# Attention heads normalised in transposed layout, with the output transposes removed, in a Macaron block of FFN, attention and FFN

## The edit

Attention: the value matrix now alternates value columns with columns of ones, so a weighted sum has a value row and a sum row side by side on the partitions, in opposite order for even and odd groups of four heads. Three SBUF-to-SBUF transfers per pair of groups bring the odd group's values into the free rows of the even group and all sums into a tile of the same layout. VectorE then takes the reciprocal of the 128x256 tile of sums and multiplies the 128x256 tile of values, once per pair. The result is the transposed operand of the output product, so both kinds of transposes and the copies behind them go; the rows of Wo are loaded in the matching order. The output product is spread over the steps of the next batch in eighths (one chunk of one half of the tokens each); in the last batch some follow in the same batch.

FFN: jobs 2 and 3 get gather buffers of their own, so that four gathers are issued without a wait for a turn; in the first FFN the load of the last expert group waits for them. The load of the query weights moves behind the last scatter of the first FFN, and shared-expert products move: number 4 ahead of the jobs in both, 5 behind them in both, 7 behind the first turns of the attention or to the end.

```diff
+        xg_first = turns2[:, SHARED // P * DIM:].rearrange("p (c d) -> p c d", d=DIM)
...
-        rec = view("att", [P, QT, 4])
...
-        vv = view("att", [P, BATCH, QT, 32])
...
+        vv = view("att", [P, BATCH, QT, 2 * HD + 2])
...
-        attn = [view("att", [P, QT, DIM]) for _ in range(2)]
-        xa = attn[::-1]
...
+        xa = [a.rearrange("p c t -> p (c t)").rearrange("p (t d) -> p t d", t=QT) for a in aT[::-1]]
...
-        aT = (aT0, xaT0.rearrange("p c t -> p (c t)")[:, 0:KC * P].rearrange("p (c q) -> p c q", c=KC))
...
         def at_bank(b, t):
-            return PS_O if b + 1 == BATCH and t == 1 else PS_A
...
 
                 for e in range(0, E, EG):
+                    if e + EG == E:
+                        for j in range(4):
+                            nc.sync.wait_ge(sem(f"xg0_{j}"), 16)
...
-            if f == 0:
-                jobs = nc.sync.to_reg(2 * rest + 5)
-                nc.sync.wait_ge(sem("gu0"), jobs)
-                nc.sync.dma_start(wq, wqkv_in[:, 0:DIM].rearrange("(c p) n -> p c n", p=P)).then_inc(sem("wqkv_in"), 16)
...
+            if f == 0:
+                nc.sync.dma_start(wq, wqkv_in[:, 0:DIM].rearrange("(c p) n -> p c n", p=P)).then_inc(sem("wqkv_in"), 16)
...
-                nc.sync.dma_start(wo, wo_in.rearrange("(c p) n -> p c n", p=P)).then_inc(sem("wo_in"), 16)
+                for g in range(2):
+                    nc.sync.dma_start(wo[g::2], wo_in.rearrange("(c g p) n -> g p c n", g=2, p=P // 2)[g]).then_inc(sem("wo_in"), 16)
...
+            def sums_of_even(p):
+
+                sp.wait_ge(sem("oT"), 2 * p + 1)
+                sp.dma_start(sums[0::2, p % 2], even[1::2, p % 2]).then_inc(sem(f"even_sums{p % 2}"), 16)
+
+            def odd_in(p):
+
+                sp.wait_ge(sem("oT"), 2 * p + 2)
+                sp.dma_start(sums[1::2, p % 2], odd[0::2]).then_inc(sem(f"odd_in{p % 2}"), 16)
+                sp.wait_ge(sem(f"even_sums{p % 2}"), 16 * (p // 2 + 1))
+                sp.dma_start(even[1::2, p % 2], odd[1::2]).then_inc(sem(f"odd_in{p % 2}"), 16)
+
             for b in range(BATCH):
+                sums_of_even(4 * b)
+                odd_in(4 * b)
+                sums_of_even(4 * b + 1)
                 if b + 2 < BATCH:
                     q_rows(b + 2, 0, HEADS // 2)
+                odd_in(4 * b + 1)
                 if b + 1 < BATCH:
                     m_rows(b + 1, 0)
+                sums_of_even(4 * b + 2)
+                odd_in(4 * b + 2)
+                sums_of_even(4 * b + 3)
                 if b + 2 < BATCH:
                     q_rows(b + 2, HEADS // 2, HEADS)
+                odd_in(4 * b + 3)
...
-                if j >= 2:
-                    pool.wait_ge(sem(f"xgt{f}"), j - 1)
-                pool.indirect_dma_start(xg[:, j % 2, :], None, xn_dram,
-                                        bass.IndirectOffsetOnAxis(ap=listu[:, j:j + 1], axis=0)).then_inc(sem(f"xg{f}_{j % 2}"), 16)
+                if j >= 4:
+                    pool.wait_ge(sem(f"xgt{f}"), j - 3 if j < 6 else j - 1)
+                place, n = (xg_first[:, j - 2, :], j) if j in (2, 3) else (xg[:, j % 2, :], j % 2)
+                pool.indirect_dma_start(place, None, xn_dram,
+                                        bass.IndirectOffsetOnAxis(ap=listu[:, j:j + 1], axis=0)).then_inc(sem(f"xg{f}_{n}"), 16)
...
             def outputs(n):
 
+                p = n // 2
                 act.wait_ge(sem("pv"), n + 1)
-                if n >= 1:
-                    act.wait_ge(sem("ot"), n)
-                act.copy(oT[:], ps[:, PS_O, 0:SEQ]).then_inc(sem("oT"), 1)
-
-            def turned(b, t):
-                act.wait_ge(sem("a_at"), QT * b + t + 1)
-                act.copy(aT[t].rearrange("p c q -> p (c q)"), ps[:, at_bank(b, t), :]).then_inc(sem("a_aT"), 1)
+                if n % 2 == 0:
+                    if p >= 2:
+                        act.wait_ge(sem("normed"), p - 1)
+                    act.copy(even[:, p % 2], ps[:, PS_O, 0:SEQ]).then_inc(sem("oT"), 1)
+                else:
+                    if p >= 1:
+                        act.wait_ge(sem(f"odd_in{(p - 1) % 2}"), 32 * ((p - 1) // 2 + 1))
+                    act.copy(odd[:], ps[:, PS_O, 0:SEQ]).then_inc(sem("oT"), 1)
 
...
             gated(2 * rest + 4, 0)
             rows_out(2 * rest + 3, 1)
             last_rows_out(2 * rest + 4, 0)
-            if f == 0:
-                shared_x(4)
-                shared_x(5)
+            shared_x(5)
             shared_h(6)
             if f == 1:
-                shared_h(7)
                 for t in range(2):
                     pairs_x(t)
+                shared_h(7)
+                for t in range(2, 5):
+                    pairs_x(t)
                 shared_x(6)
...
-                dve.tensor_copy(vv[:, b, :, 0:HD], ps[:, PS_A, SEQ:SEQ + QT * 2 * HD].rearrange("p (t d) -> p t d", t=QT)[:, :, HD:]).then_inc(sem("v_in"), 1)
+                dve.tensor_copy(vv[:, b, :, 1:2 * HD:2], ps[:, PS_A, SEQ:SEQ + QT * 2 * HD].rearrange("p (t d) -> p t d", t=QT)[:, :, HD:]).then_inc(sem("v_in"), 1)
...
-            def normalise(n):
-
-                b, q = n // 8, n % 8
-                o = ps[:, PS_A, 0:QT * P].rearrange("p (t h d) -> p t h d", t=QT, h=4)
-                dve.wait_ge(sem("ot"), n + 1)
-                dve.reciprocal(rec[:], o[:, :, :, HD]).then_inc(sem("a_rec"), 1)
-                dve.wait_ge(sem("a_rec"), n + 1)
-                dve.tensor_tensor(attn[b % 2][:, :, q * 4 * HD:(q + 1) * 4 * HD].rearrange("p t (h d) -> p t h d", h=4), o[:, :, :, 0:HD],
-                                  bc(rec[:, :, :, None], [P, QT, 4, HD]), ALU.mult).then_inc(sem("normed"), 1)
+            def normalise(p):
+
+                dve.wait_ge(sem(f"even_sums{p % 2}"), 16 * (p // 2 + 1))
+                dve.wait_ge(sem(f"odd_in{p % 2}"), 32 * (p // 2 + 1))
+                dve.reciprocal(sums[:, p % 2], sums[:, p % 2]).then_inc(sem("a_rec"), 1)
+                dve.wait_ge(sem("a_rec"), p + 1)
+                dve.tensor_tensor(aT[p // KC % 2][:, p % KC, :], even[:, p % 2], sums[:, p % 2], ALU.mult).then_inc(sem("normed"), 1)
...
-                    if n >= 2:
-                        normalise(n - 2)
+                    if n >= 4 and n % 2 == 0:
+                        normalise(n // 2 - 2)
+                    if q == 4 and b >= 1:
+                        residual(b - 1, 0)
+                    if q == 0 and b >= 2:
+                        residual(b - 2, 1)
...
                     listing()
             biases((0, 1))
-            if f == 1:
-                shared_down(4)
+            shared_down(4)
             pe.wait_ge(sem("jex"), f + 1)
             rest = pe.value_load(jm[:], min_val=JOBS_LEAST // 2 - AHEAD, max_val=JOBS // 2 - AHEAD)
-            if f == 1:
-                shared_down(5)
             biases((2,))
...
+                first = type(j) is int and j in (2, 3)
+                pe.wait_ge(sem(f"xg{f}_{j if first else par}"), n)
+                rows = xg_first if first else xg
                 for c in range(KC):
-                    ins = pe.transpose(ps[:, PS_XT + par, c * P:(c + 1) * P], xg[:, par, c * P:(c + 1) * P], ident)
+                    ins = pe.transpose(ps[:, PS_XT + par, c * P:(c + 1) * P], rows[:, par, c * P:(c + 1) * P], ident)
                 ins.then_inc(sem(f"xgt{f}"), 1)
...
-                pe.wait_ge(sem(f"y_sb{f}"), 2 * rest + 4)
-                shared_down(5)
+            pe.wait_ge(sem(f"y_sb{f}"), 2 * rest + 4)
+            shared_down(5)
             shared_up(f, 6)
             shared_up(f, 7)
             pe.wait_ge(sem(f"y_sb{f}"), 2 * rest + 5)
             shared_down(6)
-            shared_down(7)
-
-        def att_pe():
+            return shared_down
...
-                        ins = pe.matmul(o, vv[:, b, k, :], pr_blocks(n % 2, h // 2)[:, k * QT:(k + 1) * QT - k, h % 2, :],
+                        ins = pe.matmul(o, vv[:, b, k, 1 - n % 2:1 - n % 2 + 2 * HD], pr_blocks(n % 2, h // 2)[:, k * QT:(k + 1) * QT - k, h % 2, :],
...
-            def turn_back(n):
-
-                pe.wait_ge(sem("oT"), n + 1)
-                if n >= 1:
-                    pe.wait_ge(sem("normed"), n)
-                for q in range(QT):
-                    ins = pe.transpose(ps[:, PS_A, q * P:(q + 1) * P], oT[:, q * P:(q + 1) * P], ident)
-                ins.then_inc(sem("ot"), 1)
...
-            def attn_turn(b, t):
-
-                pe.wait_ge(sem("normed"), 8 * (b + 1))
-                for c in range(KC):
-                    ins = pe.transpose(ps[:, at_bank(b, t), c * P:(c + 1) * P], attn[b % 2][:, t, c * P:(c + 1) * P], ident)
-                ins.then_inc(sem("a_at"), 1)
-
-            def out_product(b, t):
-                pe.wait_ge(sem("a_aT"), QT * b + t + 1)
-                for c in range(KC):
-                    ins = pe.matmul(ps[:, at_bank(b, t), :], aT[t][:, c, :], wo[:, c, :], start=(c == 0), stop=(c == KC - 1))
-                ins.then_inc(sem("a_wo"), 1)
```

(199 more changed lines are left out.)

13 lines of the change are left out of this document (5 added, 8 removed).

## What the kernel has to compute

```python
# x: 4 x 256 tokens of 512 floats; ffn = 16 experts (top 2 of 2 of 4 groups, inner size 128) + a shared expert of 256
x = x + 0.5 * ffn(layernorm(x))
x = x + attn(layernorm(x))       # 32 query heads of 16, one key/value head, ALiBi, causal
x = x + 0.5 * ffn(layernorm(x))  # the same weights again
# attn:
qkv = hidden @ Wqkv
scores = where(causal, einsum("bqhd,bkd->bhqk", q, k) * scale + alibi, -1e30)
probs = softmax(scores)
return einsum("bhqk,bkd->bqhd", probs, v).reshape(B, S, H) @ Wo
# ffn: y = sum over experts of gate * ((silu(x @ w1 + b1) * (x @ w2 + b2)) @ w3 + b3), + the shared expert
```

## The kernel as it stood

| | before |
|---|---|
| median of three runs | 468.11 us |
| profiled execution | 468.11 us, span 466.4 us |
| first FFN, attention with its projections, second FFN (read off the chain of waits) | to about 140, to about 340, to the end |
| TensorE matmul busy | 409.4 us (88%) |
| VectorE busy | 260.2 us (56%) |
| ScalarE busy | 179.0 us (38%) |
| GpSimd busy | 162.7 us (35%) |
| share of TensorE in the chain that ended last | 63% |
| share of VectorE in it | 18% |
| share of transfers in it | 9% |

### Profiler output for the unedited kernel

The page is one execution under the profiler, slowest core; times in us unless marked ns, Lnnn a source line. Parts: engine busy times, 40 slices in busy tenths (PEclk is TensorE's granted clock), DMA queues, the critical chain, the costliest instruction groups (busy, mean ns, idle before and its releaser), DMA issues.

```text
span 466.4 us, 8464 instructions
## 1 busy us (share of the span) xinstructions
PE 409.4 (88%) x2848; PEld 287.4 (62%) x2849; DVE 260.2 (56%) x729; ACT 179.0 (38%) x300; POOL 162.7 (35%) x230
## 2 busy tenths in 40 slices
PE   1899779999988998989999899798989889999970
PEld 1686578887656766546564565344677558887740
DVE  5589412332359865778883984634239943332456
ACT  1321226655103212156672472473432316655300
POOL 2701216655304842233431242352001035566300
PEclk9999979999999999889999999899999999999996
DMA  7999954433576559112220200010120033443287
GB/s 225 322 366 314 319 197 149 170 110 135 203 280 215 166 136 212 46 36 77 72 76 4 71 4 6 2 71 24 46 91 1 1 90 131 163 130 130 104 296 286
DMA packets 48620, 63.88 MB, mean 137 GB/s; under 512 B 7750, under 2 KB 28070, under 8 KB 48548
## 3 DMA queue, kind: packets, MB, share of 16 engines
q1 hardware_dynamic: 40220, 41.51, 28.4%
q0 software_dynamic: 6368, 19.19, 12.5%
q10 hardware_dynamic: 2000, 2.76, 2.0%
HBM read 46.06 MB, written 19.79 MB: 141 GB/s over the span
## 4 chain that ended last, share of the span: by engine, by line
PE 63%; DVE 18%; DMA 9%; issue 4%; ACT 2%; SPq 1%; another core or an unknown queue 1%; ACTq 0%; DVEq 0%; POOL 0%; POOLq 0%
PE ps L1454 13%; PE ps L1461 7%; PE ps L1608 6%; PE ps L1580 5%; PE ps L1523 5%; PE ps L1319 4%; DMA arena<-xn_dram,arena 4%; PE ps L1439 3%; PE ps L1552 3%; PE ps L1358 2%; PE ps L1566 2%; DVE arena L1161 2%; PE ps L1554 2%; DMA q_dram<-arena 2%; PE ps L1590 2%
## 5 line engine op out<-in xcount | busy, mean ns | idle before, releaser
L1454 PE MATMUL ps<-arena,wj 128*128 128x128 f32 x608 | 77.1, 281 | 0.0
L1161 DVE TENSOR_REDUCE arena<-ps 128x3 f32<-128x384 f32 x128 | 67.1, 550 | 16.4 <-PE ps L1554 15.2
L1454 PEld LDWEIGHTS ps<-arena,wj 128*128 128x128 f32 x608 | 74.0, 198 | 1.3 <-issue 1.3
L761 ACT ACTIVATE arena<-ps 128x768 f32<-128x768 f32 x64 | 51.7, 811 | 50.4 <-PE ps L1568 49.7
L592 POOL TENSOR_SCALAR_AFFINE_SELECT arena<-arena 128x512 f32<-128x512 f32 x64 | 40.9, 640 | 82.8 <-ACT arena L761 82.5
L1057 DVE SCALAR_TENSOR_TENSOR arena<-ps,arena 128x128 f32<-128x128 f32 x38 | 13.3, 351 | 91.7 <-ACT arena L677 86.8
L519 POOL DMA_INDIRECT arena<-xn_dram,arena x38 | 37.0, 974 | 67.8 <-PE ps L1439 37.4
L1319 PE MATMUL ps<-arena,turns 128*128 128x256 f32 x256 | 57.4, 380 | 0.0
L1319 PEld LDWEIGHTS ps<-arena,turns 128*128 128x128 f32 x256 | 48.2, 190 | 8.3 <-issue 2.2
L524 POOL DMA_INDIRECT y_dram<-arena x38 | 38.4, 1011 | 27.2 <-DVE arena L1064 17.2
L1461 PE MATMUL ps<-w,arena 128*128 x76 | 39.4, 600 | 1.2 <-DVE arena L1057 1.2
(11 more groups left out here) (187 smaller groups left out, 606.9 us busy)
## 6 DMA issues: line engine op xcount, KB each, us to landing
arena<-y_dram SPq DMA_DIRECT2D x16, 512.0 KB, 6.9
arena<-q_dram SPq DMA_DIRECT2D x36, 128.0 KB, 2.7
xn_dram<-arena SPq DMA_DIRECT2D x16, 256.0 KB, 6.1
w<-in_L_ffn_ew_dram SPq DMA_DIRECT2D x4, 1024.0 KB, 11.3
q_dram<-arena SPq DMA_DIRECT2D x16, 192.0 KB, 2.8
x<-_attn_hidden_states_dram SPq DMA_DIRECT2D x4, 512.0 KB, 6.0
out_dram<-x SPq DMA_DIRECT2D x8, 256.0 KB, 5.7
turns<-in_L_ffn_sw_dram ACTq DMA_DIRECT2D x3, 512.0 KB, 7.1
```

Source lines behind the costliest of these rows:

```text
L761: act.activation(pr[:, n % 2, pair, :], ps[:, bank:bank + 2, :].rearrange("p a b -> p (a b)")[:, 0:768], ACT.Exp).then_inc(sem("exp"), 1)
L1161: dve.tensor_reduce(m3[:, h:h + 1, :], ps[:, bank, 0:3 * P].rearrange("p (n k) -> p n k", n=3), AX_X, ALU.max).then_inc(sem("s_max"), 1)
L1454: ins = pe.matmul(o, wj[:, par, c, n * INTER:(n + 1) * INTER], xgT[:, par, c, :], start=(c == 0), stop=(c == KC - 1))
```

## Measured

The kernel now needs 1.1% more time.

The changed kernel takes 472.16 us (median of ten runs, 469.53 to 475.43) against 467.42 us before (median of ten): a ratio of 1.0114, 95% interval 1.0073 to 1.0154. It is slower by about 1%, where 451 us was forecast.

What follows compares the result with a forecast made beforehand. The prediction took TensorE to set the attention's pace, VectorE close behind and becoming the limit in the first three batches. Gains of 5 + 7 + 5 = 17 us gave 451 us, range 441 to 463; the second FFN about cancels.

Steps and rivals of the forecast that it cites:

- three gains: Whole kernel: 5 us in the first three batches, 7 us in last batch and tail, 5 us in first FFN; 17 us.
- 5 us that were to remain in the first three batches: Attention, first three batches: the net gain entered in the sum, from an expected 4 to 6 us.
- 5 us from the early gathers: First FFN: the third gather waits, then takes 6.6 us behind expert loads; issued early it should save about 5 us.
- 7 us in the last batch and the tail: Last batch and tail: no maxima; two turns, two copies and a long product give way to short transfers, 7 us gained.
- VectorE becomes the limit of the first three batches: Attention, first three batches: normalisation adds 0.9 us per pair, 11 us over twelve pairs, beside 50.9 us of maxima on VectorE.
- 1.4 us for a reciprocal: Attention normalisation: estimated VectorE time for a 256-element reciprocal, from some 5 ns per element and about 160 ns fixed.
- TensorE saves about 13 us in these batches: Attention, first three batches: TensorE saves about 13 us through the removed turns.
- some 20 us on the chain: Attention: of the removed turns, 13.6 and 5.0 us, and 5.1 us idle before, some 20 us lies on the chain.
- 4 to 6 us of it remain: Attention, first three batches: of TensorE's saving of about 13 us, 4 to 6 us remain once VectorE limits.
- VectorE's extra 11 us: Attention, first three batches: longer normalisations add 0.9 us per pair, 11 us over the twelve pairs.
- the query weights, arriving later, may cost 1 us at the border to the attention: First FFN's terms: the query weights arriving later may cost 1 us.

## Afterwards

### Why the prediction was wrong

The main cause of the measured outcome is the reciprocal. The change turns 32 reciprocals of 8 columns into 16 of 256 columns, one per softmax sum and head dimension instead of one per sum, and one takes 1.75 us of VectorE. In the first three batches VectorE and TensorE hand each other two score banks, the buffers that hold the scores of the next batch, and VectorE's row maxima, which free a bank, stand behind the reciprocals: the 23 intervals from the first to the 24th step went from 89.8 to 99.8 us, the reciprocals hold 14.0 us of the chain that ended last there, and with the division replaced by a cheap fill, everything else in place, they took 88.4 us and the kernel 457.75 us (ratio to before 0.985 instead of 1.011). Part of this loss comes by way of TensorE's clock: its mean granted clock in these intervals was 1.00 before, 0.95 after and 1.00 again without the division, worth at most about 5 us (an estimate, 0.05 of 99.8 us). The second cause is a new wait in the first FFN: without it the ratio fell from 1.011 to 1.003.

The forecast was a sum of three gains. Two of them failed: 5 us that were to remain in the first three batches, where 9.9 us were lost, and 5 us from the early gathers, where the first FFN lost 4.7 us. The third, 7 us in the last batch and the tail, came out at 10.5 us.

- **That VectorE becomes the limit of the first three batches: right in kind, wrong in what is left.** The forecast took 1.4 us for a reciprocal, from about 5 ns per element, worked out from one of 8 elements that took 198 ns and a fixed part borrowed from a multiply. It measured 1,746 ns for 256 elements and 945 ns for 128: about 6.3 ns per element, (1746 - 945) / 128. With the multiply, 0.47 us, a pair costs 2.2 us instead of the 0.98 us of two normalisations before, 1.2 us more where 0.9 us was taken (its own figures, 1.4 + 0.4 - 0.98, give 0.8). All in all VectorE's busy time in the 23 intervals grew by 14.3 us instead of 11. The Trainium skill says in "VectorE: DVE Perf Modes", section "First, the fixed hardware budget", that VectorE's reciprocal is an iterated divide with a repeat count of 8. The trace agrees in so far as it is slow per element: 1,746 ns, where a fill of the same 128x256 tile took 284 ns; the count itself no run shows.
- **That TensorE saves about 13 us in these batches: mis-sized.** It added up the busy times of the removed transposes, 13.6 and 5.0 us over the attention, and the idle time before them, and put some 20 us on the chain. But these matmuls overlap with their neighbours: a pair of transposes at a mean of 294 ns each held the chain for 0.22 us, 0.44 us where it had to wait. In the chain of the kernel before, from 198 to 345 us, the turning back has 5.9% and the batch turns 3.0%, 13.1 us together and not 20; in the 23 intervals it is 7.0 us. With the division out, and the granted clock at 1.00 as before, TensorE's busy time in the 23 intervals fell from 85.6 to 80.3 us, and the stretch by 1.4 us.
- **That 4 to 6 us of it remain: wrong by sign, and the step that broke the forecast there.** The forecast set VectorE's extra 11 us against a saving of TensorE of 13 us as if only the busier engine counted; the difference would be 2 us, and for 4 to 6 us it gave no working. VectorE was busy 66.6 of 89.8 us before and 80.9 of 99.8 us after, yet its idle time gave the reciprocals no room. It is not spread evenly: from 238 to 242 us VectorE was busy 3.86 us and TensorE 2.22 us, and from 242 to 246 us VectorE 1.77 us and TensorE 3.75 us at a granted clock of 0.57. Where VectorE is full, there is nothing for a faster TensorE to gain, and a reciprocal lengthens the step. On the chain the reciprocals hold 14.0 us and the maxima 15.2 us instead of 8.1, against the 7.0 us of the turns that went. Splitting the reciprocal in two, with the second half behind the next maxima, did not help (103.2 us).
- **That the last batch and the tail gain 7 us: right, and more.** The last eight intervals took 22.5 instead of 29.5 us, and the tail up to the next router product 16.6 instead of 20.1 us, 10.5 us in all. There are no maxima there, and the reciprocals hide nearly: with the division replaced by a fill the eight intervals took 21.5 us. Four-chunk products with a residual behind each give way to single chunks, which is the likely source of the gain; no run shows it by itself. The granted clock was 0.94 in the eight intervals before and 1.00 after, worth at most 1.8 us of it (an estimate, 0.06 of 30.3 us).
- **That issuing two gathers early saves 5 us in the first FFN: wrong.** The third gather, 6.6 us in the chain, was seen as the limit. But TensorE stood idle for it for only 2.73 us, and behind it stood another limit. ScalarE waits for all four groups of expert weights before its loop over the jobs, and the transfer engines are full until the last group has landed. In the kernel before that cost nothing that shows: ScalarE's waits there, up to 72 us, were for TensorE. The change holds the last loads back until four gathers are in, and the transfer engines run nearly dry around 57 us: the loads land at 71.4 us, ScalarE idles 10.4 us, and the last expert product starts 4.7 us later than before. With the wait taken out it starts at 122.55 us against 122.04 us before, ScalarE still idling 6.5 us for the loads: the loss is gone, but no gain comes. The prediction did not ask who waits for the loads that were now ordered behind the gathers.
- **That the query weights, arriving later, may cost 1 us at the border to the attention: 2.7 us in the profiled execution, but not a steady loss.** A product of the shared expert now waits for a result that VectorE makes only after two combined tiles and their statistics. TensorE idles 4.3 us at 136.7 us, and from 141 to 145 us its granted clock is 0.50, the lower level of 1.2 GHz, so that product takes 3.75 us instead of 1.95 us. Yet the runs that change nothing at this border, only the gather wait or the reciprocals, show the same idle time and a slow product of 3.5 to 3.75 us, and took 84.2, 84.8, 85.0 and 87.7 us for the stretch that took 84.6 us before and 87.3 us after. So the 2.7 us come and go with something further on in the stretch, and what it is stays open.

### What to carry to other kernels

Before a transposed layout that saves transposes, count what it does to the element-wise work: sums replicated over 16 rows make 16 times the reciprocals per sum, and a reciprocal costs some 6 ns per column here, 1,746 ns for 256 columns, where a multiply of the same tile took 473 ns in the mean. Where two engines hand two buffers to each other, idle time in the totals is no proof of room: look at short stretches, where one engine may be full and then the other (here 14.3 us more of busy time on an engine that was 74% busy lengthened the steps by 10.0 us). Size added work, and removed matmuls too, by their share of the chain and not by the sum of their durations. And when a transfer is moved ahead of others, ask what waits for those others: here one wait for all weights, which cost nothing that showed before, left no gain.

### What was not expected of the hardware

The reciprocal's cost per column: 1,746 ns for 128x256, 945 ns for 128x128, 198 ns for 128x8, all float32, so that even 8 columns gave a fair hint and the estimate from them came out a fifth low. TensorE's clock: work added to VectorE also slowed TensorE, whose mean granted clock in the 23 intervals went from 1.00 to 0.95, and to 0.93 with the reciprocals cut in halves; how large a part of the loss this is the runs don't separate, beyond the 5 us at most that were worked out above. The 48 on-chip transfers of 64 KB took 1.8 us each from issue to landing in the median. With the division in they were not the limit: the reciprocal waited 5.6 us for them in all, from 190 to 350 us. With the division replaced by a fill, the issue of query loads ahead of them and one transfer of 3.01 us came onto the chain, 6.7 us in 23 intervals.
